# Context and quartered weights ahead of x, pair-wise head group 7, uncentred transposes and LoRA products spread over the attention units, on eight cores

**Trace summary.** The page is one execution under the profiler, slowest core; times in us unless marked ns, Lnnn a source line. Parts: engine busy times, 40 slices in busy tenths (PEclk is TensorE's granted clock), DMA queues, the critical chain, the costliest instruction groups (busy, mean ns, idle before and its releaser), DMA issues.

```text
span 190.9 us, 2593 instructions; the slowest of 8 cores (174.1 to 190.9 us)
## 1 busy us (share of the span) xinstructions
PE 180.6 (95%) x909; PEld 148.4 (78%) x912; DVE 146.2 (77%) x194; ACT 129.3 (68%) x233; POOL 42.8 (22%) x43
## 2 busy tenths in 40 slices
PE   5979998999999999999999999999989988999994
PEld 2557685888988888898888889888876555899963
DVE  1769798799996689568768998885777697876282
ACT  2188889999877958878795885864955515993110
POOL 2700032003005015011000206000088538181010
PEclk9999999988888888888888888888888888888887
DMA  5899999999999999998999997870991000000001
GB/s 129 266 311 321 338 354 338 354 328 346 335 338 352 328 342 316 270 318 270 261 297 312 318 332 210 283 246 3 204 308 39 0 0 0 0 5 0 0 0 55
DMA packets 8685, 42.11 MB, mean 221 GB/s; under 512 B 1121, under 2 KB 2401, under 8 KB 4066
## 3 DMA queue, kind: packets, MB, share of 16 engines
q1 hardware_dynamic: 8674, 41.97, 68.8%
HBM read 41.70 MB, written 0.26 MB: 220 GB/s over the span
## 4 chain that ended last, share of the span: by engine, by line
PE 77%; DMA 11%; DVE 5%; ACT 3%; issue 1%; SPq 1%; ACTq 0%; DVEq 0%
PE pY L588 13%; DMA raw<-in_w 11%; PE pK L588 11%; PE pQ L588 10%; PE pV L588 10%; PE pA L667 5%; PE pS L652 4%; PE pX L631 3%; PE pX L866 3%; PE pT L631 2%; PE pQ L851 1%; ACT w_hi L408 1%; DVE w_lo L944 1%; PE pV L851 1%; PE pA L866 1%
## 5 line engine op out<-in xcount | busy, mean ns | idle before, releaser
L944 DVE TENSOR_TENSOR w_lo<-raw,w_hi 128x2048 fp32r<-128x2048 f32 (+2 forms) x52 | 79.1, 1552 | 16.0 <-ACT w_hi L408 16.0
L408 ACT ACTIVATE w_hi<-raw 128x512 fp32r<-128x512 f32 (+2 forms) x57 | 70.0, 1264 | 8.0 <-DMA raw<-in_w 7.9
L372 POOL TENSOR_TENSOR pb<-pb,mb 128x512 f32<-128x512 f32 x8 | 16.6, 2081 | 92.5 <-DMA pb<-in_pos_bias 92.5
L447 ACT ACTIVATE Pr<-S,nmax 128x128 f32<-128x128 f32 x32 | 12.4, 391 | 8.8 <-DVE nmax L1009 8.8
L364 POOL TENSOR_TENSOR w_lo<-raw,w_hi 128x512 fp32r<-128x512 f32 x8 | 10.1, 1278 | 6.0 <-ACT w_hi L408 6.0
L667 PEld LDWEIGHTS pA<-PT,V 128*128 128x128 f32 x64 | 9.7, 219 | 1.6 <-ACT PT L408 1.0
L667 PE MATMUL pA<-PT,V 128*128 128x128 f32 x64 | 9.9, 306 | 0.7 <-ACT PT L408 0.7
L588 PE MATMUL pY<-w_hi,aT_hi 128*128 128x512 f32 x32 | 10.4, 454 | 0.0
L588 PE MATMUL pY<-w_lo,aT_hi 128*128 128x512 f32 x32 | 10.0, 440 | 0.0
L588 PE MATMUL pY<-w_hi,aT_lo 128*128 128x512 f32 x32 | 9.8, 433 | 0.0
L1006 DVE TENSOR_TENSOR S<-pS,pb 128x512 f32<-128x512 f32 x8 | 5.5, 688 | 5.3 <-PE pS L652 5.3
(11 more groups left out here) (294 smaller groups left out, 400.0 us busy)
## 6 DMA issues: line engine op xcount, KB each, us to landing
raw<-in_w SPq DMA_DIRECT2D x32, 1024.0 KB, 10.5
pb<-in_pos_bias SPq DMA_DIRECT2D x8, 256.0 KB, 11.1
spare<-in_ffn_w SPq DMA_DIRECT2D x1, 1024.0 KB, 10.9
raw<-in_wq SPq DMA_DIRECT2D x1, 1024.0 KB, 7.1
raw<-in_wo SPq DMA_DIRECT2D x1, 1024.0 KB, 7.6
raw<-in_w1T SPq DMA_DIRECT2D x1, 1024.0 KB, 10.4
raw<-in_wkv SPq DMA_DIRECT2D x1, 512.0 KB, 6.8
y<-in_x SPq DMA_DIRECT2D x1, 256.0 KB, 2.8
```

Of the source, the lines that this page charges most:

```text
L372: pool.tensor_tensor(bias, bias, mb[:, :].unsqueeze(1).to_broadcast([P, GH, P]), ALU.add)\
L408: act.activation(dst, src, ACT.Copy).then_inc(said, 1)
L447: act.activation(Pr[:, i, :], S[:, i, :], ACT.Exp, bias=nmax[:, i:i + 1], accum_out=ssum[:, i:i + 1]).then_inc(exp_done, 1)
L944: dve.tensor_tensor(dst, src, hi.bitcast(F32), ALU.subtract).then_inc(said, 1)
```

**Timings so far.**

| what | value |
|---|---|
| time, median of 3 (lowest, highest) | 194.24 us (193.51, 194.94) |
| the profiled execution's own time | 192.62 us |
| its span, slowest core | 190.9 us (cores: 174.1 to 190.9) |
| TensorE matmul busy | 180.6 us, 95% |
| VectorE, ScalarE, GpSimd busy | 146.2, 129.3, 42.8 us |
| moved by DMA | 42.11 MB, mean 221 GB/s |
| mean granted TensorE clock, that core | 0.850 |
| chain that ended last | PE 77%, DMA 11%, DVE 5%, ACT 3% |

**Task.**

```python
x = x + L0_xattn(layernorm(x), ctx, mask, pos_bias, ln_weight, w_q, w_k, w_v, w_out)
#   RMS norm inside, 32 heads of 128, out = hidden + attn @ w_out.T
x = x + L0_ffn(layernorm(x), weight)
#   int8 rounding of rows and of weights, product, float16 result
x = x + L1_xattn(layernorm(x), ctx, ctx, Wq, Wk, Wv, Wo)
#   32 heads of 16, 8 key/value heads
x = x + L1_ffn(layernorm(x), lora_A, lora_B, W, bias, lora_weights)
#   x @ W.T + bias + sum over 8 adapters of (x A^T) (2 w B)^T
```

**Modification.**

- Loads: the context goes first, then k of group 0 in four DMAs of a quarter each, then x, then v and q of group 0 in quarters. The weights of the RMS norm and the mask are issued by ScalarE's queue. The second group's k, q and v are no longer split in quarters. TensorE starts with the products of k and v; the residual's product into pY moves from ahead of v to behind the second k. Of the matmuls that nobody reads, eight at the start and one later stay.
- Group 7: probabilities and attention output are copied in two halves, in two banks each, and the output product waits for each half. The four FFN transposes move behind the output product.
- Norms: the rows before the second attention and before the last FFN are transposed without their mean subtracted; the mean is put back behind the product, as a row factor times the column sums of the weight (products with ones). For the second norm, the float16 FFN result and the attention rows are added up in PSUM by two transposing matmuls, and the norm's scale moves into the exponential.
- LoRA: the four products run one each after scores of unit 0 and 1 and in units 1 and 2, and VectorE merges them there; the column sums of the merged weight are added by GpSimd.

```diff
-QUARTERED = PIECES[0:6]
+QUARTERED = PIECES[0:3]
...
-KEEP_START = [8, 8, 4]
+KEEP_START = 8
...
 KEEP_UNITS = [0, 1, 0]
...
-            sp.dma_start(row_b[0:1, :], lnw.unsqueeze(0)).then_inc(lnw_in, 16)
+            def load_quarters(piece):
+                i = PIECES.index(piece)
+                for c, cols in enumerate(QUARTERS):
+                    sp.dma_start(raw[i][:, cols], w0[i][:, cols]).then_inc(quarter_in[i][c], 16)
+            sp.dma_start(craw[:, :, :], ctxT).then_inc(c_in, 16)
+            load_quarters(("k", 0))
             sp.dma_start(y[:, :], x).then_inc(x_in, 16)
-            sp.dma_start(craw[:, :, :], ctxT).then_inc(c_in, 16)
-            load(("k", 0))
-            load(("v", 0))
-            load(("q", 0))
-            sp.dma_start(mask8[:, :].bitcast(U32), mask).then_inc(mask_in, 16)
...
             power(1)
...
+            lo_wq1(2)
+            lo_wq1(3)
+            spread_keys(1)
             power(2)
             lo(("wo1", 0))
+            pool.wait_ge(w1_merged, DC)
+            w1 = chunked(source(("w1", 0)))
+            pool.tensor_tensor(wsum[:, :], w1[:, 0, :], w1[:, 1, :], ALU.add).then_inc(wsum_done, 1)
+            for c in (2, 3):
+                pool.wait_ge(wsum_done, c - 1)
+                pool.tensor_tensor(wsum[:, :], wsum[:, :], w1[:, c, :], ALU.add).then_inc(wsum_done, 1)
             lo(("w1", 0))
+            pool.wait_ge(bias_in, 16)
+            for e, cols in enumerate(HALVES):
+                pool.wait_ge(x3_rows, e + 1)
+                pool.tensor_tensor(yb[:, cols], y[:, cols], row_b[:, cols], ALU.add).then_inc(yb_done, 1)
             power(3)
...
+            act.dma_start(row_b[0:1, :], lnw.unsqueeze(0)).then_inc(lnw_in, 16)
+            act.dma_start(mask8[:, :].bitcast(U32), mask).then_inc(mask_in, 16)
             act.wait_ge(c_in, 16)
             copy(cT[0][:, :, :], craw[:, :, :], c_hi)
-            hi(("k", 0))
+            for c in range(DC):
+                hi_quarter(("k", 0), c)
+            hi_quarter(("v", 0), 0)
+            evac_k(0)
+            for c in range(1, DC):
+                hi_quarter(("v", 0), c)
+            hi_quarter(("q", 0), 0)
             act.wait_ge(xt_done, 1)
             act.wait_ge(lnw_out, 1)
             for c in range(DC):
-                act.activation(xT[0][:, c, :], chunked(pX)[:, c, :], ACT.Copy, scale=lnw_col[:, c:c + 1])\
+                act.activation(xT[0][:, c, :], chunked(pT)[:, c, :], ACT.Copy, scale=lnw_col[:, c:c + 1])\
                     .then_inc(x_hi, 1)
-            hi(("v", 0))
-            evac_k(0)
-            hi(("q", 0))
+            hi_quarter(("q", 0), 1)
             evac_v(0)
+            hi_quarter(("q", 0), 2)
             evac_kT(0)
+            hi_quarter(("q", 0), 3)
             hi(("k", 1))
             evac_q(0)
             hi(("q", 1))
...
-            evac_probs(G - 1)
-            attn_hi(G - 1)
-            hi(("wq1", 0))
+            for e in range(2):
+                act.wait_ge(t7_done, e + 1)
+                copy(PT[:, HALVES[e]], (pT, pV)[e][:, HALVES[e]], pt7_out)
+            for e in range(2):
+                act.wait_ge(pv7_done, e + 1)
+                wait(act, done["o"], G - 2)
+                copy(aT[(G - 1) % 2][0][:, PAIRS[e], :], chunked((pA, pX)[e])[:, PAIRS[e], :], a7_hi)
+            act.wait_ge(*landed(("wq1", 0)))
+            act.wait_ge(*slot_free(("wq1", 0)))
+            for cols in QUARTERS:
+                copy(part(("wq1", 0), 0)[:, cols], source(("wq1", 0))[:, cols], wq1_hi)
+            act.wait_ge(lora_in, 32)
+            act.wait_ge(loraw_in, 16)
+            act.activation(lora_up, lora_up, ACT.Copy, scale=lora_weight[:, :]).then_inc(up_scaled, 1)
...
-                    cols = slice((n - 2) * D, (n - 1) * D)
+                if W1_UNIT <= n < W1_UNIT + DC:
+                    act.wait_ge(w1_merged, n - W1_UNIT + 1)
+                    cols = slice((n - W1_UNIT) * D, (n - W1_UNIT + 1) * D)
                     copy(part(("w1", 0), 0)[:, cols], source(("w1", 0))[:, cols], w1_hi)
...
-            warm(KEEP_START[0])
+            warm(KEEP_START)
+            project("k", 0)
             pe.wait_ge(one_set, 1)
             pe.wait_ge(lnw_in, 16)
             for c in range(DC):
                 mm = pe.matmul(pA[:, c:c + 1], row_b[0:1, c * P:(c + 1) * P], one[0:1, :], start=True, stop=True)
             mm.then_inc(lnw_spread, 1)
-            warm(KEEP_START[1])
+            project("v", 0)
             pe.wait_ge(xn_done, 1)
-            transposes(pX, lambda c: xn[:, c * P:(c + 1) * P], xt_done)
-            warm(KEEP_START[2])
-            project("k", 0)
-            pe.wait_ge(y_init, 1)
-            pe.matmul(pY[:, :], ident[:, :], y[:, :], start=True, stop=False)
-            project("v", 0)
+            transposes(pT, lambda c: xn[:, c * P:(c + 1) * P], xt_done)
             transpose_k(0)
             project("q", 0)
             project("k", 1)
+            pe.wait_ge(y_init, 1)
+            pe.matmul(pY[:, :], ident[:, :], y[:, :], start=True, stop=False)
             transpose_q(0)
...
-            transpose_probs(G - 1)
-            attend(G - 1)
+            def transpose_probs_pairs():
+                pe.wait_ge(normed, G)
+                pe.wait_ge(pt_out, G - 1)
+                pe.wait_ge(v_out, G)
+                for e in range(2):
+                    for i in (2 * e, 2 * e + 1):
+                        mm = pe.transpose((pT, pV)[e][:, i * P:(i + 1) * P], Pr[:, i, :], ident[:, :])
+                    mm.then_inc(t7_done, 1)
+            def attend_pairs():
+                pe.wait_ge(a_lo, G - 1)
+                pe.wait_ge(qT_out, G)
+                for e in range(2):
+                    pe.wait_ge(pt7_out, e + 1)
+                    for i in (2 * e, 2 * e + 1):
+                        cols = slice(i * P, (i + 1) * P)
+                        mm = pe.matmul((pA, pX)[e][:, cols], V[(G - 1) % 2][:, cols], PT[:, cols], start=True, stop=True)
+                    mm.then_inc(pv7_done, 1)
+            def output_pairs():
+                pe.wait_ge(*hi_ready(("o", G - 1)))
+                stat, mov = aT[(G - 1) % 2], weights(("o", G - 1))
+                for t, (a, b) in enumerate(TERMS):
+                    for c in range(DC):
+                        if b:
+                            pe.wait_ge(o7_lo, c // 2 + 1)
+                        else:
+                            pe.wait_ge((a7_hi, a7_lo)[a], c // 2 + 1)
+                        mm = pe.matmul(pY[:, :], stat[a][:, c, :], mov[b][:, c, :], start=False,
+                                       stop=(t == 2 and c == DC - 1))
+                mm.then_inc(done["o"], 1)
+            transpose_probs_pairs()
...
                 ffn_transpose(c)
-            output(G - 1)
-            pe.wait_ge(qT_out, G)
-            lora(0, pX)
-            pe.wait_ge(a_lo, G)
-            lora(1, pA)
             pe.wait_ge(v1_out, 1)
             pe.wait_ge(wscale_done, 1)
             for c in range(DC):
                 mm = pe.matmul(pK[:, c * P:(c + 1) * P], wscale[:, c:c + 1].to_broadcast([P, P]), ident[:, :],
                                start=True, stop=True)
             mm.then_inc(wsb_t, 1)
-            pe.wait_ge(k1_lo, 1)
-            lora(2, pQ)
+            def column_sums(i, over):
+                if i == 0:
+                    pe.wait_ge(ones_set, 3)
+                    pe.wait_ge(k1_lo, 1)
+                for c in over:
+                    pe.wait_ge((wq1_hi, wq1_lo)[i], (c + 1, DC)[i])
+                    mm = pe.matmul(pQ[:, :], onesr[:, :], weights(("wq1", 0))[i][:, c, :], start=(i + c == 0),
+                                   stop=(i == 1 and c == DC - 1))
+                if i == 1 and over[-1] == DC - 1:
+                    mm.then_inc(qcol_done, 1)
+            column_sums(0, range(DC))
+            pe.wait_ge(h2_done, 1)
+            pe.wait_ge(a7_lo, 2)
+            for e, bank in enumerate(X2T):
+                for c in (2 * e, 2 * e + 1):
+                    pe.matmul(bank[:, c * P:(c + 1) * P], h[:, c * P:(c + 1) * P], ident[:, :], start=(c == 2 * e),
+                              stop=False)
             for e, bank in enumerate(XQT):
                 pe.wait_ge(ffn_t_out, e + 1)
...
-            lora(3, pT)
-            keep_clock(KEEP_NORM, pV)
-            pe.wait_ge(v1_out, 1)
+            for e, bank in enumerate(X2T):
+                column_sums(1, range(DC)[PAIRS[e]])
+                pe.wait_ge(o16_done, e + 1)
+                for c in (2 * e, 2 * e + 1):
+                    mm = pe.matmul(bank[:, c * P:(c + 1) * P], o16[:, c * P:(c + 1) * P], identh[:, :], start=False,
+                                   stop=(c == 2 * e + 1))
+                mm.then_inc(x2t_done, 1)
             def transpose_half(e, bank, src, said):
                 for c in (2 * e, 2 * e + 1):
                     mm = pe.transpose(bank[:, c * P:(c + 1) * P], src[:, c * P:(c + 1) * P], ident[:, :])
                 mm.then_inc(said, 1)
```

(107 more changed lines are left out.)

142 lines of the change are left out of this document (71 added, 71 removed).

**Estimate beforehand.** The prediction took one chain of TensorE work to bound the kernel, its start set by the DMA engines. Terms of 5.5 us gained against 4.2 lost gave 1.3 us faster, 192.9 us; the range was 189.6 to 196.2 us.

**After the run.** Change in run time: -4.2%.

The changed kernel took 186.12 us (median of four executions, 184.94 to 186.96) against 194.59 us for the kernel before (193.51 to 196.56): a ratio of 0.9578, 95% interval 0.9468 to 0.9689.

A forecast was written before the change was run, and what follows sets the result against it.

The forecast's parts named there:

- the first sentence: Whole kernel: almost all time is one TensorE chain, so changes count only where TensorE waits or its instructions come or go.
- start: second k whole, residual's product moved: Start: second k lands about as before; rounding it whole delays products, residual's 1.02 us product moves in; 1.2 us lost.
- group 7 in halves, up to the quantised product: Group 7: copies, attention and output product overlap in halves, FFN transposes leave the way; 1.4 us gained.
- rows not centred, up to the product with Wq: Around the quantised FFN: no wait for the mean, subtraction and second sum go; product with Wq starts some 2 us sooner.
- LoRA products in the units, merges and idle matmuls out: Units: nearly 5 us added, 1.8 us filling waits, 3 us lost; removed idle matmuls and merges perhaps gain 0.7 us.
- the end, not centred: Last output product to last FFN: mean and subtraction go, short column-sum products come; 1.4 us gained.
- The way to the other side: Start loses 3 us through later x and whole second pieces, LoRA products cost full time in the units: about 196.5 us.

**Why the prediction was wrong.**

The prediction was 1.3 us faster, 192.9 us; measured were 186.1 us against 194.6.

**The main cause is TensorE's clock, which the prediction took as given.** In the kernel before, pairs of neighbouring cores fell to a granted clock of 0.81 of full speed within the first 40 us, and stayed there for 150 us or more. By its times this happened in every execution of the comparison: in the profiled execution core 2 took 190.9 us at a mean of 0.85 and core 1 took 174.2 us at 1.00. In the changed kernel no pair of four executions was cut, and its cores took 180 to 185 us. The cut is worth 16.7 us between two cores of the same execution, the change itself costs 7.9 us on that uncut core (182.1 against 174.2), and 7.9 less 16.7 is about what was measured. That the time fell, as was forecast, is luck: where no pair is cut in either kernel the changed one is slower, 186.1 us against 179.3.

**It is the start of the change that keeps the clock up.** With the changed order of loads and first products alone, none of 16 pairs was cut and the kernel took 183.5 us. With everything but that start, 10 of 16 pairs were cut and it took 195.1 us. On the same chip the kernel before had 15 of 28 pairs cut.

**What in the start does it is half shown.** Without 12 matmuls that nobody reads, which kept TensorE busy ahead of the first product, the kernel before had 1 of 16 pairs cut and took 179.0 us otherwise; so they belong to what brings the cut on in that order. VectorE and ScalarE were as busy without them from 12 to 16 us as in the kernel before (for 3.8 and 3.4 to 4.0 of 4 us), so less work on those two is not what spared that kernel. But with 16 such matmuls added, and in a second run with all gaps of the first 30 us filled with them, the changed kernel had no pair of 16 cut, so the new order resists them. What sets the new order apart (fewer full-precision products, or less work on VectorE and ScalarE in the same microseconds, or cores that come to them less together, as their first loads ran at 57 to 160 GB/s) stays open: with real products as fillers 1 pair of 20 was cut, on a chip where the kernel before had only 4 of 52, and moving one fp32 product out of the start made no difference there (5 of 44). Nor is the new order immune: with its first pieces loaded whole 2 of 16 pairs were cut, and that execution took 204.4 us.

**The step that failed** is the first sentence: that almost all of the time is one chain of TensorE work, so that a change counts only where TensorE waits or where its instructions come or go. The length of that chain was read on a core whose clock had been cut, and it was not asked what had cut it, although four of the eight cores stood in the same trace at 0.99 or more, some 15 us shorter. On one of these TensorE was 58% of the chain that ended last, where it was 77% on the cut core. What the runs showed in its place is that the change moves the clock of the whole chain: its start alone took the time from 193.3 to 183.5 us, by a cut that did not come, while the sum of its steps is a loss.

**The terms of the sum, on core 1, which was not cut in either kernel.** The lag is how much later the same step starts in the changed kernel.

| step of the prediction | predicted | measured | from |
|---|---|---|---|
| start: second k whole, residual's product moved | 1.2 lost | 5.6 lost | group 2's transposes at 59.62, then 65.17 us |
| group 7 in halves, up to the quantised product | 1.4 gained | 0.6 gained | lag 5.6, then 5.0 |
| rows not centred, up to the product with Wq | 2 gained | 1.4 gained | lag 5.0, then 3.6 |
| LoRA products in the units, merges and idle matmuls out | 3 lost, 0.7 gained | 5.4 lost | lag 3.6, then 9.0 |
| the end, not centred | 1.4 gained | 1.1 gained | lag 9.0, then 7.9 |

- These sizes hold on another core: core 5, at 1.000 in both kernels, gives 5.4 lost, 0.3 gained, 1.4 gained, 5.4 lost and 1.1 gained, and a further 1.0 us lost between groups 2 and 7, whose cause stays open: 9.0 us at the last FFN.
- The start was mis-sized most. The prediction had the second k land where it did before, at 20.57 us; on the slowest core it was rounded at 25.26 us, after ScalarE had waited 1.13 us for its load. It did not look at what the later x holds up: in the new order VectorE makes the low parts of the first k (from 10.19 us) before it turns to x, so the statistics of x moved from 4.47 to 12.78 us, its rounding from 11.99 to 19.78 us, and the q of group 0 waits for that, with the rounding of q's later quarters behind it in ScalarE's order. Loading the first pieces whole again repaired the slow first loads (253 GB/s against 63 on core 1 between 4 and 8 us) and left the time at 185.4 us, with group 2 about 1 us sooner, so the loads are a small part of the loss at most. Nor is it the residual's product: moved alone in the kernel before, it left the time at 179.5 us against 179.6. How the rest divides between the order and the second pieces loaded whole was not taken apart.
- The units were mis-sized next. Four LoRA products of about a microsecond each in a stretch where TensorE has hardly a gap are the better part of the 5.4 us. Beyond them, the first exponentials came 1.3 us further behind, as VectorE now has one more small operation (the scaled maximum) before them, and one LoRA product waited 0.76 us for VectorE's merge. This split is read from the trace; no run took it apart. The way to the other side that the prediction named (x later at the start, the LoRA products at full time in the units) had both places right.
- Group 7 and both norms went the way that was predicted, each somewhat smaller; together they gained 3.1 us instead of 4.8, read without a cut, while the prediction's durations were those of the cut clock.

The Trainium skill, page "TensorE: Matmul & The Clock Gate", section "Part 1: The HAM clock gate (the "warmup" mystery)", describes a peak-current limit that takes a whole die to 13/16 of TensorE's clock once a third core of it runs dense matmuls, holds it while the load lasts, and depends on the data. The level agrees, as 13/16 is 0.8125 and the rows say 0.81. The extent does not: here a pair was cut while the other pair of its die stayed at 0.99 to 1.00, six cut cores of two executions came back to 1.00 at about 175 us with TensorE still busy, and the changed kernel ran from 60 to 100 us with TensorE busy for all 40 us on eight cores at 1.00. The measurement decides.

**What to carry to other kernels.**

Before a profile's durations go into a forecast, look at every core's granted clock: if cores of one execution differ, the time is set by what cut the slowest, and durations read on it are those of a cut clock. Matmuls that only keep TensorE busy ahead of the real work can cost the whole kernel's pace; here dropping 12 of them was worth 14 us in three of four executions (193.3 to 179.0 us), and no reordering was needed. And compare versions both with and without the cut, since a version that wins only by avoiding it (186 us against 194) may lose where there is none (186 against 179).

**What the runs showed of the hardware.**

- The cut falls on pairs of neighbouring cores, from none to four pairs of the four, and on other pairs in the next execution. In the trace of the kernel before it came at about 16 us (cores 6 and 7) or 39 us (cores 2 and 3). The first two came back to 1.00 at about 175 us with TensorE still busy, the others stayed at 0.81 to their end at 190 us. With the start of the change undone cores 0, 1, 4 and 5 fell at about 16 us and came back at about 175 us too. In both traces the cores that were past 40 us without a cut kept the full clock through the same work.
- How often it comes differs widely: 15 of 28, 18 of 28, 8 of 24 and 4 of 52 pairs of the same kernel in the four blocks of runs. Three chips were used; the second and the third of these numbers are from the same one, so the chip alone does not set the rate.
- Four DMAs of 256 KB in place of one of 1 MB for each of the first weights moved 57 to 160 GB/s by core in the stretch from 4 to 8 us, where DMAs of 1 MB in the otherwise same kernel moved 201 to 253; from 8 to 12 us the quartered loads moved 360 to 392 GB/s.
